# A gated linear-attention kernel: the second LayerNorm's variance on all partitions, quartered masks, and the input's reciprocal root on ScalarE and GpSimd

**Profiler page.** The page is one execution under the profiler, slowest core; times in us unless marked ns, Lnnn a source line. Parts: engine busy times, 40 slices in busy tenths (PEclk is TensorE's granted clock), DMA queues, the critical chain, the costliest instruction groups (busy, mean ns, idle before and its releaser), DMA issues.

```text
span 911.5 us, 37478 instructions
## 1 busy us (share of the span) xinstructions
PE 825.7 (91%) x16904; PEld 609.7 (67%) x16904; DVE 663.9 (73%) x1234; ACT 536.5 (59%) x1263; POOL 391.4 (43%) x472
## 2 busy tenths in 40 slices
PE   2677889999989999987889999999999999999986
PEld 1344545555555555553578888889888898888974
DVE  6778778888878888863558486684866848578487
ACT  1457668676778888873472634536355363553635
POOL 6556645656556666630043417053170521706110
PEclk9889989999999999999999999999999999999999
DMA  7005200000000000000250000000000000000000
GB/s 236 2 1 203 100 1 16 15 21 24 13 1 1 1 2 1 1 1 1 68 129 4 4 4 16 4 15 4 6 13 4 15 4 10 10 4 16 4 15 9
DMA packets 14512, 22.80 MB, mean 25 GB/s; under 512 B 3684, under 2 KB 11664, under 8 KB 13840
## 3 DMA queue, kind: packets, MB, share of 16 engines
q1 hardware_dynamic: 14352, 20.40, 7.3%
HBM read 19.34 MB, written 1.05 MB: 22 GB/s over the span
## 4 chain that ended last, share of the span: by engine, by line
PE 45%; DVE 2%; DMA 1%; SPq 1%; issue 1%; ACT 1%; ACTq 0%; DVEq 0%
PE psum L1539 19%; PE psum L1593 9%; PE psum L1548 9%; PE psum L1577 7%; DMA o_s<-in_L_attn_Wo 1%; DVE v_s L1445 1%; SPq L1306 1%; PE psum L1563 1%; DVE o_s L1470 0%; ACT wo_sb L1382 0%; DVE recip L1459 0%; ACT q_s L1360 0%; ACT denom L1367 0%; ACT y_sb L1375 0%; DVE y_sb L1296 0%
## 5 line engine op out<-in xcount | busy, mean ns | idle before, releaser
L1539 PE MATMUL psum<-xn_t,lin_w 128*64 128x128 f16 x6144 | 189.5, 220 | 2.9 <-ACT q_s L1360 1.4
L1539 PEld LDWEIGHTS psum<-xn_t,lin_w 128*64 128x64 f16 x6144 | 174.9, 110 | 17.3 <-issue 15.0
L1327 POOL TENSOR_TENSOR k_acc<-k_acc,v_s 128x1024 f32<-128x1024 f32 x49 | 115.8, 2364 | 35.7 <-ACT v_s L1354 31.7
L1395 ACT ACTIVATE lin_w<-o_s 128x256 f16<-128x256 f32 x256 | 89.6, 411 | 66.5 <-PE psum L1593 65.1
L1481 DVE TENSOR_TENSOR lin_w<-o_s,lin_w 128x256 f16<-128x256 f32 x256 | 92.9, 418 | 41.0 <-ACT lin_w L1395 41.0
L542 ACT ACTIVATE prob<-psum,negmax,rn 128x128 f32<-128x128 f32 x256 | 113.1, 464 | 4.1 <-POOL negmax L426 2.7
L1292 POOL TENSOR_TENSOR y_sb<-y_sb,y_low 128x256 f32<-128x256 f32 x7 | 5.1, 728 | 231.3 <-ACT y_low L1375 231.3
L1593 PE MATMUL psum<-wo_sb,lin_w 64*128 64x256 f16 (+1 forms) x2048 | 99.4, 243 | 2.7 <-DVE lin_w L1481 2.7
L1548 PE MATMUL psum<-xn_t,lin_w 128*128 128x256 f16 x768 | 93.7, 273 | 1.0 <-PEq L174 1.0
L1354 ACT ACTIVATE v_s<-psum 128x1024 f32<-128x1024 f32 x49 | 50.2, 1024 | 73.1 <-PE psum L1548 73.1
L1445 DVE TENSOR_TENSOR v_s<-psum,k_sum 128x1024 f32<-128x1024 f32 x64 | 78.3, 1224 | 19.8 <-PE psum L1539 19.0
(11 more groups left out here) (164 smaller groups left out, 1367.4 us busy)
## 6 DMA issues: line engine op xcount, KB each, us to landing
o_s<-in_L_attn_Wo SPq DMA_DIRECT2D x16, 256.0 KB, 7.2
lin_w<-in_L_attn_Wq SPq DMA_DIRECT2D x1, 2048.0 KB, 7.7
lin_w<-in_L_attn_Wk SPq DMA_DIRECT2D x1, 2048.0 KB, 13.2
lin_w<-in_L_attn_Wv SPq DMA_DIRECT2D x1, 2048.0 KB, 17.6
lin_w<-in_L_attn_Wo SPq DMA_DIRECT2D x4, 512.0 KB, 3.6
wqkv_sb<-in_L_ffn_wqkv SPq DMA_DIRECT2D x2, 768.0 KB, 5.7
lin_w<-in_L_attn_x SPq DMA_DIRECT2D x2, 512.0 KB, 6.2
lin_w<-rotary SPq DMA_DIRECT2D x1, 1024.0 KB, 7.7
```

The lines of the kernel that those rows point to most:

```text
L1327: nc.gpsimd.tensor_tensor(k_acc[:, :, :], k_acc[:, :, :], k_parts[n], ALU.add).then_inc(k_added, 1)
L1395: nc.scalar.activation(o_half(c, piece, HIGH), o_piece(piece), ACT.Copy).then_inc(o_high, 1)
L1539: last = nc.tensor.matmul(by_head(kind, g)[h * HALF:(h + 1) * HALF, n, :], weight(WEIGHT[kind], i, a), xn_t[:, b, t, h, :], start=(k == 0) ...
```

**Starting point.**

| | before |
|---|---|
| median of 3 runs | 913.23 us (913.13 to 914.83) |
| profiled execution: time, span | 913.36 us, 911.5 us |
| TensorE matmul busy | 825.7 us (91%) |
| VectorE busy | 663.9 us (73%) |
| ScalarE busy | 536.5 us (59%) |
| GpSimd busy | 391.4 us (43%) |

**Task.**

```python
xn = layernorm(x)                      # x: (4, 512, 128)
s  = linear_attention(xn)              # 64 heads of 64, relu features, @ Wo + bo
g  = silu(ffn(xn))                     # two layers, local attention + gated MLP
out = x + s * g
# one layer of ffn, 8 heads of 64, windows of 64 tokens:
q, k, v = split(shift_token(x) @ wqkv)
q, k = rotary_xpos(l2norm(q) * qs, l2norm(k) * ks)
sim = where(mask(i < j or i > j + 64 or j == -1), -max, (8 * q) @ k.T)   # own and previous window
x = x + (softmax(sim) @ v) @ wo
h = shift_token(x)
h = (h - mean(h)) / sqrt(var(h) + 1e-5) * lg + lb                  # the second LayerNorm
a, gt = split(h @ w1 + b1)
x = x + (a * gelu(gt)) @ w2 + b2
```

**Patch.** Three parts. (1) The variance of a unit is one product with a matrix of 1/128, so that all partitions hold it; seed, refinement and division then work on 128x512 tiles, with no diagonal and no spread. The refinement moves to the end of GpSimd's step, the division behind the maximum on VectorE. (2) The mask of the scores is written by four products of 64x64 in place of two of 128x128. (3) The input LayerNorm's reciprocal root, eleven VectorE operations for each half, becomes a logarithm and an exponential on ScalarE and four GpSimd operations; variance and copies of the second half move in the first steps.

```diff
-        ln_x, ln_log, ln_w, rstd = (sb(n, [P, UT]) for n in ("ln_x", "ln_log", "ln_w", "rstd"))
+        ln_x, ln_log, ln_w, rstd = (sb(n, [P, 2 * FC]) for n in ("ln_x", "ln_log", "ln_w", "rstd"))
...
# GpSimd
+            def refine_input(h):
+                chunks = slice(h * HC, (h + 1) * HC)
+                refine(stat[:, 0, chunks], stat[:, 3, chunks], stat[:, 1, chunks], input_seeded, input_newton, h)
+            refine_input(0)
             nc.gpsimd.memset(ffn[:, :, :, :], 0.0).then_inc(consts, 1)
...
             for s in STEPS:
-                u = unit_of(s, "var")
-                if u is not None:
-                    refine(rstd[:, :], ln_x[:, :], ln_w[:, :], ln_seed_ready, ln_newton, u)
                 if is_tile(s + LEAD - 1):
                     floor_norms(s + LEAD - 1)
+                if s == -LEAD + 2:
+                    refine_input(1)
                 if is_tile(s + 1):
                     negate_max(s + 1)
...
                 if is_tile(s + LEAD):
                     add_parts(s + LEAD)
+                u = unit_of(s, "var")
+                if u is not None:
+                    refine(rstd[:, :], ln_x[:, :], ln_w[:, :], ln_seed_ready, ln_newton, u)
# ScalarE
+            def seed_input(h):
+                chunks = slice(h * HC, (h + 1) * HC)
+                act.wait_ge(stat_step, nth(h, 4, 3))
+                nc.scalar.activation(stat[:, 2, chunks], stat[:, 3, chunks], ACT.Ln).then_inc(input_log, 1)
+                act.wait_ge(input_log, h + 1)
+                nc.scalar.activation(stat[:, 0, chunks], stat[:, 2, chunks], ACT.Exp, scale=-0.5).then_inc(input_seeded, 1)
...
-            def spread_deviation(u):
-                act.wait_ge(ln_newton, nth(u, NEWTON, 3))
-                for t in range(UT):
-                    last = nc.scalar.activation(diag[:, t * P:(t + 1) * P], ident[:, :], ACT.Identity,
-                                                scale=rstd[:, t:t + 1])
-                last.then_inc(diag_ready, 1)
# VectorE
-                rsqrt(nc, dve, stat[:, 0, chunks], stat[:, 3, chunks], stat[:, 1, chunks], rsqrt_step, h * RSQRT_STEPS)
...
-                nc.vector.tensor_scalar(ln_x[:, :], psum[:, F_BANK, 0:UT], LN_EPS, None, ALU.add).then_inc(var_kept, 1)
+                nc.vector.tensor_scalar(ln_x[:, :], psum[:, F_BANK, :], LN_EPS, None, ALU.add).then_inc(var_kept, 1)
...
-                dve.wait_ge(spread_filled, u + 1)
-                nc.vector.tensor_tensor(h2n[:, :], hc[:, :], psum[:, F_BANK, :], ALU.mult).then_inc(h2_ready, 1)
+                dve.wait_ge(ln_newton, nth(u, NEWTON, 3))
+                nc.vector.tensor_tensor(h2n[:, :], hc[:, :], rstd[:, :], ALU.mult).then_inc(h2_ready, 1)
...
-                if unit_of(s, "g") is not None:
-                    divide_by_deviation(unit_of(s, "g"))
                 if is_tile(s + LEAD - 1):
                     sum_squares(s + LEAD - 1)
+                if s == -LEAD + 1:
+                    variance_of_input(1)
+                if s == -LEAD + 2:
+                    keep_normalised(1)
                 if is_tile(s + 1):
                     find_max(s + 1)
                 if is_tile(s):
                     keep_first(s)
...
+                if unit_of(s, "g") is not None:
+                    divide_by_deviation(unit_of(s, "g"))
                 if 0 <= s - PEAK_STEP < SPLITS:
                     find_peak(s - PEAK_STEP)
# TensorE
-                hidden_keys = mask_h[:, 1 + n % 2 if w else 0, :].unsqueeze(1).broadcast_to([P, FH // 2, 2 * WIN])
                 for r in range(2):
-                    nc.tensor.matmul(psum[:, S_BANK + r, :].rearrange("p (i k) -> p i k", k=2 * WIN), ident_h[:, :],
-                                     hidden_keys, start=True, stop=False)
+                    for b in range(2):
+                        rows = rows_at(r)
+                        hidden_keys = mask_h[rows, int(w == 0), side(n, b), :].unsqueeze(1)
+                        nc.tensor.matmul(psum[rows_at(b), S_BANK + r, :].rearrange("p (i k) -> p i k", k=2 * WIN),
+                                         ident_h[rows, rows], hidden_keys.broadcast_to([HALF, FH // 2, 2 * WIN]),
+                                         start=True, stop=False)
...
-                for t in range(UT):
-                    last = nc.tensor.matmul(psum[:, F_BANK, t:t + 1], hsq[:, t * P:(t + 1) * P], mean_col[:, :],
-                                            start=True, stop=True)
-                last.then_inc(var_filled, 1)
-
-            def spread(u):
-                pe.wait_ge(diag_ready, u + 1)
-                nc.tensor.matmul(psum[:, F_BANK, :], ones_m[:, :], diag[:, :], start=True, stop=True) \
-                    .then_inc(spread_filled, 1)
+                nc.tensor.matmul(psum[:, F_BANK, :], mean_m[:, :], hsq[:, :], start=True, stop=True).then_inc(var_filled, 1)
```

More of the change, by code:

```diff
@@ L33 @@
 MASKED = -1e20
-RSQRT_GUESS = 0x5F3759DF + 1
 CT = 64
@@ L60, in nth @@
     return i * per_turn + k + 1
[L63 to L79, removed]
 def build(nc, x, wq, wk, wv, wo, bo, wqkv, q_scale, k_scale, fwo, ln_g, ln_b,
@@ L185, in gate_branch @@
         b1_sb = sb("b1_sb", [P, DEPTH, 2, NF])
-        mean_col = sb("mean_col", [P, 1])
-        ones_m = sb("ones_m", [P, P])
+        mean_m = sb("mean_m", [P, P])
         centre_m = sb("centre_m", [P, P])
         ident_h = sb("ident_h", [P, P], BF16)
-        mask_f = sb("mask_f", [P, 3, 2, WIN])
-        mask_h = sb("mask_h", [P, 3, 2 * WIN], BF16)
+        mask_f = sb("mask_f", [P, 2, 2, 2, WIN])
+        mask_h = sb("mask_h", [P, 2, 2, 2 * WIN], BF16)
         qk_sq = sb("qk_sq", [P, 2 * FH, FD])
@@ L210, in gate_branch @@
         hsq = sb("hsq", [P, 2 * FC])
-        diag = sb("diag", [P, 2 * FC])
         h2n = sb("h2n", [P, 2 * FC])
-        ln_x, ln_log, ln_w, rstd = (sb(n, [P, UT]) for n in ("ln_x", "ln_log", "ln_w", "rstd"))
+        ln_x, ln_log, ln_w, rstd = (sb(n, [P, 2 * FC]) for n in ("ln_x", "ln_log", "ln_w", "rstd"))
         g_act = sb("g_act", [P, NF, 2 * FC])
@@ L232, in gate_branch @@
             sem("var_filled"), sem("var_kept"), sem("ln_log_ready"), sem("ln_seed_ready"), sem("ln_newton"))
-        diag_ready, spread_filled, h2_ready = sem("diag_ready"), sem("spread_filled"), sem("h2_ready")
+        h2_ready = sem("h2_ready")
         g_filled, g_kept, gelu_ready = sem("g_filled"), sem("g_kept"), sem("gelu_ready")
@@ L252, in gate_branch @@
         ident_zero, ident_ready = sem("ident_zero"), sem("ident_ready")
-        stat_step, rsqrt_step = sem("stat_step"), sem("input_rsqrt_step")
+        stat_step = sem("stat_step")
+        input_log, input_seeded, input_newton = sem("input_log"), sem("input_seeded"), sem("input_newton")
         centred, squared, xn_ready = sem("centred"), sem("squared"), sem("xn_ready")
@@ L292, in gate_branch @@
         SUMS = (O_BANK, F_BANK)
-        CONSTS = 26
+        CONSTS = 25
         NEWTON = 4
@@ L385, in _ @@
             pool.wait_ge(ident_ready, 1)
-            nc.gpsimd.memset(mask_f[:, :, :, :], 0.0).then_inc(consts, 1)
+            nc.gpsimd.memset(mask_f[:, :, :, :, :], 0.0).then_inc(consts, 1)
             pool.wait_ge(consts, 1)
[L388 to L396, removed]
+            for r in range(2):
+                rows = rows_at(r)
+                for own in range(2):
+                    nc.gpsimd.affine_select(out=mask_f[rows, :, own, own, :], in_=mask_f[rows, :, own, own, :],
+                                            compare_op=ALU.is_ge, fill=MASKED, base=0, pattern=[[0, 2], [-1, WIN]],
+                                            channel_multiplier=1).then_inc(consts, 1)
+                    nc.gpsimd.affine_select(out=mask_f[rows, 0, own, 1 - own, :], in_=mask_f[rows, 0, own, 1 - own, :],
                                             compare_op=ALU.is_ge, fill=MASKED, base=0, pattern=[[1, WIN]],
                                             channel_multiplier=-1).then_inc(consts, 1)
-                nc.gpsimd.memset(mask_f[rows, 0, 1 - b, :], MASKED).then_inc(consts, 1)
+                    nc.gpsimd.memset(mask_f[rows, 1, own, 1 - own, :], MASKED).then_inc(consts, 1)
             pool.wait_ge(consts, 13)
-            nc.gpsimd.tensor_copy(mask_h[:, :, :].rearrange("p n (t k) -> p n t k", k=WIN), mask_f[:, :, :, :]).then_inc(consts, 1)
+            nc.gpsimd.tensor_copy(mask_h[:, :, :, :].rearrange("p f s k -> p (f s k)"),
+                                  mask_f[:, :, :, :, :].rearrange("p f s t k -> p (f s t k)")).then_inc(consts, 1)
             nc.gpsimd.tensor_copy(ident_h[:, :], ident[:, :]).then_inc(consts, 1)
@@ L409, in _ @@
             pool.wait_ge(consts, 19)
-            nc.gpsimd.memset(mean_col[:, :], 1.0 / DIM).then_inc(consts, 1)
-            nc.gpsimd.memset(ones_m[:, :], 1.0).then_inc(consts, 1)
+            nc.gpsimd.memset(mean_m[:, :], 1.0 / DIM).then_inc(consts, 1)
             nc.gpsimd.memset(o_t[:, :, :, 0:1], 0.0).then_inc(consts, 1)
@@ L414, in _, with refine @@
```

(31 more changed lines are left out.)

**Outcome.** The edit cost 0.65% of the run time.

The changed kernel takes 919.24 us (median of 5 runs, 917.74 to 922.57) against 913.5 us (5 runs, 913.13 to 914.83): ratio 1.0065, 95% interval 1.0043 to 1.0087, so it is 4 to 8 us slower. The profiled execution took 919.24 us with a span of 917.5 us.

What follows compares the result with a forecast made beforehand. The prediction took the gate phase as the bound, with VectorE almost without pause after the exponentials and the linear branch untouched. Terms 8.4 + 3.8 - 3 - 4.5 = +4.7 us gave 917.9 us; it predicted 917.5 us, range 908.5 to 924.5.

Steps and rivals of the forecast that it cites:

- How the refinement delays the tiles: Gate phase: GpSimd's 4.2 us refinement holds back the negated maximum; exponentials 1.9 us later, VectorE's step end about 1.1 us.
- The cost under the tiles: Six units under running tiles: step end delayed about 1.1 us, wider variance copy about 0.3 us, +8.4 us in all.
- The last two units: Last two units, no tiles to hide in: refinement and wider seed, less diagonal's activations and one spread, about +3.8 us.
- The masks: Gate phase scores: four quarter products save about 0.2 us where the maximum waits for TensorE, perhaps 16 tiles: -3 us.
- The input's root: Start of the kernel: the input's reciprocal root leaves VectorE, with the rest expected to give -4.5 us.
- The other side that the forecast named: Gate phase: refinement finds gaps, exponentials not delayed, mask and input gains stay alone, about 908 us; chance of faster 0.22.

**Why the prediction held in its sum, and where its terms were off.**

**The main cause.** The forecast was a slower kernel, 917.5 us, and 919.24 us was measured. The loss is GpSimd's refinement of the reciprocal deviation over 512 columns, four operations of 4.20 us together for each of the eight MLP units (four tiles, 512 tokens each). With these operations alone left out, the changed kernel fell from a ratio of 1.0065 to 0.9844 of the time before, some 20 us. With the old variance put back and the other two parts of the change kept, it fell to 0.9885.

**How the refinement delays the tiles (right, with one delay too small).** The step was that GpSimd, busy at the end of its step, holds back the floor of the norms and the negated maximum, and so ScalarE's exponentials. The trace shows just that. The refinement, expected to last 4.2 us, took 4.20 us, though partly by luck: each operation was priced at 1.04 us, and they took 1.04, 1.27, 0.62 and 1.27 us. The exponentials started 3.24 us behind the maximum, against 0.33 us with the refinement left out for the six units that have tiles beside them: 2.9 us later, where 1.9 had been forecast. VectorE's division waited 0.96 us for GpSimd in that step; 1.1 had been forecast.

**The cost under the tiles (right for two units, too small for four).** It was put at 1.1 us for the refinement and 0.3 us for the wider variance copy, 1.4 us a unit and 8.4 us for six. Take as the measure the time from one tile's maximum on VectorE to the next, over the three tiles of a unit's variance and division, and compare with the kernel that has the old variance but the new masks and input root. The six units then cost 4.1, 1.4, 1.4, 2.2, 2.2 and 2.2 us, 13.6 us in all. In the trace 10.8 us of this were lost by the last tile, since in two early steps the kernel with the old variance ran at a lower granted clock (0.86, against 0.98 and 1.00).

The step used to size the cost was that of the third unit. It had two reductions of weight peaks on VectorE, 1.21 us each, which delayed that step anyway and hid part of the wait. In the last three of the six units VectorE has one operation of 1.28 us there. Without refinement the time between the maxima is 13.40 us in the first kind of step and 12.34 in the second; with it, it is 14.46 in both. In the first unit the refinement began only with the maximum, not 1.70 us ahead of it, VectorE's division waited 2.70 us, and TensorE stood for 3.63 us and then ran 4 us at a granted clock of 0.50. That step took 17.86 us, and 16.85 in the kernel with the refinement left out of the last two units alone; the six kernels without a wide refinement there took 11.66 to 12.28. With the refinement left out under the tiles alone, the ratio was 0.9941.

**The last two units (the wait about right, the clock left out).** These have no tiles beside them, and their longer chain was priced at 3.8 us over the old one. From the last maximum to the linear branch the changed kernel took 53.64 us. The kernel before took 50.26 us, 3.4 us less, which looks like the forecast but is luck: a low granted clock cost that kernel as much there (0.66 from 432 to 436 us), and with the masks alone changed, so with the same code behind the last tile, it took 46.87 us at a clock of 1.00. With the old variance, the new masks and the new input root, it took 46.88 us, again at 1.00, so the longer chain cost 6.8 us.

What the step left out is TensorE's clock. With the refinement left out of these two units alone, the stretch fell by 8.6 us, and the ratio was 0.9960. TensorE's pauses ahead of the products with the MLP's hidden weights were then 0.86 and 1.44 us, not 3.04 and 3.86: 4.6 us of waiting. The six products behind each took 2.81 us, not 5.46 at a granted clock of 0.50 (1.2 GHz) and 4.15 at 0.66 on the mean: 4.0 us of slow products. Taken from the 6.8 us, these leave 2.8 us for the wait that the forecast had priced. The Trainium skill's page "TensorE: Matmul & The Clock Gate", section "What's actually happening", says that the throttled state is the default and activity releases it; the slow products behind the longer pauses agree with that. In the kernel before, though, the last unit's six products ran slow too, 4.5 us, behind a pause of 0.78 us, so the pauses are not shown to be the only cause.

**The masks (shown in part).** Quarter products that run together were to save 0.2 us at some 16 tiles, 3 us. In the trace the score products start 0.24 us after the mask's, in place of 0.52 us, and with the masks alone the lead over the kernel before grows by 0.33 to 0.36 us at each of three early tiles with no unit beside them. The total with the masks alone was 0.9985 (0.9963 to 1.0007): some 1.4 us, with 3 us inside the interval and zero as well.

**The input's root (right, a little too small).** Taking it off VectorE was to give 4.5 us. Done alone, it put the kernel 5.5 us ahead by the second tile, and 5.3 us of that lead remained when the linear branch began; the ratio was 0.9913 (0.9885 to 0.9941). Masks and input root together gave 0.9885, some 10.5 us, where 7.5 us had been forecast.

So both sides of the sum were undersized, a cost of about 16 us forecast as 12 and a gain of about 10.5 us forecast as 7.5, and the errors largely cancelled. That the sum came within 2 us is luck in that measure; the direction and the mechanism are not. The other side that the forecast named, a refinement that finds gaps and hides at 908 us, did not happen.

**What stays open.** The refinement was left out or put back in its old form, but the wide one was never moved to another place in GpSimd's step or to another engine, so its place and its engine are not told apart. In the two profiled executions of before and after, the linear branch differs by 3.3 us in the same code, by the granted clock: 1.00 in all windows but the last before, 0.67 in the first 5 us and 0.66 in a window near the end after. It took 467.2 us with the whole refinement left out and 469.7 us with the old variance, against 466.5 us with the change, so it isn't the refinement's doing; what sets these dips was not tried.

**What to carry to other kernels.**

Before a small operation is widened to save a broadcast, price it on the engine that will run it, and ask which short operation stands behind it in that engine's order: here 4.20 us of refinement stood ahead of a 0.20 us negated maximum that all exponentials wait for. The wide form lost nothing once its refinement was gone; whether another engine or place would carry that refinement was not tried. Size a delay in every kind of step that it will meet: here it cost 1.4 us where other work on VectorE hid part of it, 2.2 us where little did, and 4.1 us in the first unit. In a tail with one chain, add to a wait what TensorE's next products may take at the lower clock; here 4.0 us of slow products stood beside 4.6 us of waiting.

**What was not expected of the hardware.**

GpSimd's multiplication of two different 128x512 tiles took 1.27 us, that of a tile with itself 1.04 us, and the one-input operation 0.62 us. And a tiny operation is not always short there: in a later unit the negated maximum, 128x8, moved by the refinement so that it ran beside VectorE's 1.28 us weight split, took 1.19 us in place of 0.20. The changed kernel's timeline there:

```profile
365.86 1.28 DVE L821 SCALAR_TENSOR_TENSOR lin_w<-lin_w,w_scale 128x1024 f16<-128x1024 f32 x1
366.01 1.19 POOL L421 TENSOR_TENSOR negmax<-smax,rn 128x8 f32<-128x8 f32 x1
...
367.24 0.46 ACT L536 ACTIVATE prob<-psum,negmax,rn 128x128 f32<-128x128 f32 x1 [0.21 <-POOL negmax L421]
```

The exponentials waited only 0.21 us for it, so it is a small part of that unit's loss. What made it slow was not tried.
